# Attention and top-2 expert layer on eight cores: reordered opening, two key heads placed by other engines, a re-slotted router, and expert biases in one pass

### What is the reference?

```python
# per batch: T = 512 tokens, C = 128 channels, 16 heads of 8 channels
q, k, v = x @ Wq.T + bq, x @ Wk.T + bk, x @ Wv.T + bv
scores = einsum('bqhd,bkhd->bhqk', q, k) * attn_scale
out = softmax(where(mask, -inf, scores)) @ v            # chunked causal mask
x = layernorm(x + out @ Wo.T + bo)
probs = softmax(x @ Wg)                                 # 8 experts
top_vals, top_idx = top_k(probs, 2); top_vals /= top_vals.sum(-1)
scores = sum(onehot(top_idx) * top_vals)                # shares, 8 a token
h = relu(x @ W1[e] + b1[e])                             # hidden 256
y = sum_e(scores[e] * (h @ W2[e] + b2[e]))
out = layernorm(x + y)
```

### Which lines change?

The Sync queue places only head 3 of group 0; it issues the stack writes between the key placements of group 1. ScalarE no longer scales the queries of groups 2 and 3 before the first split but behind the placing of key head 0, and places key head 2; VectorE places key head 1 in one operation. GpSimd's zero fills move behind its splits. Ten warming products stand at the start in place of eight. In the router of batch 0 several stages are put one to three slots later, and six hidden layers in place of five come before the end of attention. The biases go through one f32r pass, with their high and low parts and those of the shares stacked in two zeroed tiles, built by ScalarE and VectorE; the products come later in the plan.

```diff
-BEFORE_END = (89, 92, 94, 95, 95)
+BEFORE_END = (88, 90, 91, 94, 95, 95)
-PLACED_ON_SCALAR = (0, 1)
+PLACED_BY_DMA = 3
-WARM_UPS = 8
+WARM_UPS = 10
...
+    put(90, "bias_rows")
...
-            (82, ("first_scaled", 0)), (77, ("first_scaled", 1)), (83, ("rows_T",)),
-            (83, ("copy_rows",)), (82, ("split_rows",)), (86, ("logits",)), (85, ("copy_logits",)),
-            (87, ("logits_T",)), (87, ("less_max",)), (87, ("exp_logits",)), (87, ("find_top",)),
-            (89, ("place_shares",)), (91, ("weights_T",)), (91, ("copy_weights",)), (89, ("spread",))))
+            (82, ("first_scaled", 0)), (77, ("first_scaled", 1)), (84, ("rows_T",)),
+            (84, ("copy_rows",)), (82, ("split_rows",)), (86, ("logits",)), (87, ("copy_logits",)),
+            (89, ("logits_T",)), (87, ("less_max",)), (90, ("exp_logits",)), (87, ("find_top",)),
+            (89, ("place_shares",)), (93, ("weights_T",)), (93, ("copy_weights",)), (89, ("spread",)),
+            (94, ("share_high",)), (94, ("share_low",))))
...
-    put(s + 4, "biases_out", 0)
+    put(s + 10, "biases_out", 0)
...
+            (s + 30, ("share_high",)), (s + 32, ("share_low",))))
...
-    put(s + 40, "biases_out", 1)
+    put(s + 50, "biases_out", 1)
...
-            for g in range(STACKED_GROUPS):
-                place_keys(g)
-            for w in (1, 0):
-                write_stack(0, w)
+            place_keys(0, PLACED_BY_DMA)
+            place_keys(1, 0)
+            write_stack(0, 1, (0, 1))
+            place_keys(1, 1)
+            write_stack(0, 1, (2,))
+            write_stack(0, 0)
+            place_keys(1, 2)
+            place_keys(1, 3)
...
             pool.wait_ge(own_copied, 2)
-            G.memset(queries[DATA:P, STACKED_GROUPS:NG, :].bitcast(F32), 0.0).then_inc(queries_zeroed, 1)
-            pool.wait_ge(queries_zeroed, 1)
-            G.memset(lgT[:, :], 0.0).then_inc(lgT_set, 1)
-            pool.wait_ge(lgT_set, 1)
-            G.memset(queries[DATA:P, NG:B * NG, :].bitcast(F32), 0.0).then_inc(queries_zeroed, 1)
-            pool.wait_ge(queries_zeroed, 2)
...
             for w in (1, 0):
                 split_own(0, w)
+            pool.wait_ge(own_low_done, 2)
+            G.memset(queries[DATA:P, STACKED_GROUPS:NG, :].bitcast(F32), 0.0).then_inc(queries_zeroed, 1)
+            pool.wait_ge(queries_zeroed, 1)
+            G.memset(share_rows[:, :].bitcast(F32), 0.0)
+            G.memset(b2_rows[:, :].bitcast(F32), 0.0).then_inc(rows_zeroed, 1)
+            G.memset(lgT[:, :], 0.0).then_inc(lgT_set, 1)
+            pool.wait_ge(lgT_set, 1)
+            G.memset(queries[DATA:P, NG:B * NG, :].bitcast(F32), 0.0).then_inc(queries_zeroed, 1)
+            pool.wait_ge(queries_zeroed, 2)
...
             def biases_out(b):
-                pe.wait_ge(packed_loaded, 16)
-                pe.wait_ge(scT_copied, b + 1)
+                pe.wait_ge(b2_rows_set, 2)
+                pe.wait_ge(share_rows_done, b + 1)
                 for half in range(2):
                     at = slice(half * T // 2, (half + 1) * T // 2)
-                    mm = nc.tensor.matmul(y_half(b, half), packed[0:E, B2:B2 + C], scT[:, b, at], start=False, stop=False)
+                    mm = nc.tensor.matmul(y_half(b, half), b2_rows[:, :], share_rows[:, at], start=False, stop=False)
+                mm.then_inc(biases_done, 1)
...
-            for g in range(1, NG):
-                scale_queries(g)
+            scale_queries(1)
...
+            def share_high(b):
+                act.wait_ge(scT_copied, b + 1)
+                act.wait_ge(rows_zeroed, 1)
+                if b:
+
+                    act.wait_ge(biases_done, b)
+                for at in (0, ROWS):
+                    A(share_rows[at:at + E, :], scT[:, b, :], ACT.Identity).then_inc(share_high_done, 1)
...
-            for n in range(2 * STACKED_GROUPS):
-                if n == 2:
-
-                    act.wait_ge(*stacked(0))
-                    act.wait_ge(row_of_set, 1)
-                    act.wait_ge(keys_zeroed[0], ZERO_STEPS[0])
-                    for j in PLACED_ON_SCALAR:
-                        A(k_head[:, j, :], high[:, KEYS[0], :].bitcast(F32), ACT.Identity,
-                          bias=one_rows[:, j:j + 1], scale=row_of[:, j:j + 1]).then_inc(keys_in[j], 16)
-                high_qk(n)
+            def place_keys(j):
+
+                act.wait_ge(*stacked(0))
+                act.wait_ge(row_of_set, 1)
+                act.wait_ge(keys_zeroed[0], 1)
+                A(k_head[:, j, :], high[:, KEYS[0], :].bitcast(F32), ACT.Identity,
+                  bias=one_rows[:, j:j + 1], scale=row_of[:, j:j + 1]).then_inc(keys_in[j], 16)
+
+            high_qk(0)
+            high_qk(1)
+            place_keys(0)
+            scale_queries(2)
+            scale_queries(3)
+            place_keys(2)
+            high_qk(2)
+            high_qk(3)
...
-            V.tensor_copy(k_head[:, 2:GH, :], one_rows[:, 2:GH].unsqueeze(2).broadcast_to([P, 2, T])).then_inc(keys_zeroed[0], 1)
+            j = PLACED_BY_DMA
+            V.tensor_copy(k_head[:, j, :], one_rows[:, j:j + 1].broadcast_to([P, T])).then_inc(keys_zeroed[0], 1)
...
+            def bias_rows():
+
+                dve.wait_ge(packed_loaded, 16)
+                dve.wait_ge(rows_zeroed, 1)
+                b2 = packed[0:E, B2:B2 + C]
+                link(V.tensor_copy(b2_rows[0:E, :], b2))
+                V.tensor_tensor(b2_rows[ROWS:ROWS + E, :], b2, b2_rows[0:E, :].bitcast(F32), ALU.subtract).then_inc(b2_rows_set, 1)
+                V.tensor_copy(b2_rows[2 * ROWS:2 * ROWS + E, :], b2).then_inc(b2_rows_set, 1)
+
+            def share_low(b):
+
+                dve.wait_ge(share_high_done, 2 * b + 1)
+                V.tensor_tensor(share_rows[2 * ROWS:2 * ROWS + E, :], scT[:, b, :], share_rows[0:E, :].bitcast(F32),
+                                ALU.subtract).then_inc(share_rows_done, 1)
...
             stack_qk(0)
             stack_qk(1)
+            dve.wait_ge(stack_done, 1)
+            V.tensor_scalar(k_head[:, 1, :], high[:, KEYS[0], :].bitcast(F32), row_of[:, 1:2], one_rows[:, 1:2],
+                            ALU.mult, ALU.add).then_inc(keys_in[1], 16)
```

More of the change, by code:

```diff
@@ L172, in plan @@
             (s + 23, ("logits_T",)), (s + 23, ("less_max",)), (s + 23, ("exp_logits",)), (s + 23, ("find_top",)),
-            (s + 25, ("place_shares",)), (s + 28, ("weights_T",)), (s + 28, ("copy_weights",)), (s + 28, ("spread",))))
+            (s + 25, ("place_shares",)), (s + 28, ("weights_T",)), (s + 28, ("copy_weights",)), (s + 28, ("spread",)),
+            (s + 30, ("share_high",)), (s + 32, ("share_low",))))
     first_hidden = [*BEFORE_END, *range(s + 5, s + 5 + 2 * (HU - len(BEFORE_END)), 2)]
@@ L270, in moe_attention_kernel @@
         scT = sb("scT", [E, B, T])
+        share_rows = sb("share_rows", [P, T], F32R)
+        b2_rows = sb("b2_rows", [P, C], F32R)
         sbc = sb("sbc", [P, E, T])
@@ L383, in moe_attention_kernel @@
         scT_copied = sem("scT_copied")
+        rows_zeroed = sem("rows_zeroed")
+        b2_rows_set = sem("b2_rows_set")
+        share_high_done = sem("share_high_done")
+        share_rows_done = sem("share_rows_done")
+        biases_done = sem("biases_done")
         h_done = sem("h_done")
@@ L420, in turn_bank, with y_bank @@
             return (M, ST[1] if b == B - 1 else M)[half]
+        def y_bank(b):
             return (("Y", Y), ("ST0", ST[0]))[b]
@@ L496, in load_x, with place_keys, write_stack @@
                 sp.dma_start(x_tok[:, b], x_in[b]).then_inc(x_loaded[b], 16)
-            def place_keys(n):
-                g = n
-                sp.wait_ge(*stacked(2 * n))
+            def place_keys(g, j):
+                sp.wait_ge(*stacked(2 * g))
                 sp.wait_ge(keys_zeroed[g], ZERO_STEPS[g])
[L503 to L511, removed]
+                r, h = rows_of(j), GH * g + j
+                sp.dma_start(k_head[r, h, :].bitcast(F32), high[r, KEYS[g], :].bitcast(F32)).then_inc(keys_in[h], 16)
+            def write_stack(b, w, parts=range(SPLIT)):
+                for n in parts:
+                    s = sorted(range(SPLIT), key=lambda s: s == 2 - w)[n]
                     part, ready = ((own_high, own_high_done), (own_low, own_low_done))[int(s == 2 - w)]
@@ L1126, in second_scaled @@
                     ins.then_inc(out_act_done, 1)
-            stages = {"first_scaled": first_scaled, "split_own": split_own, "put_rows": put_rows, "place_v": place_v, "split_high": split_high,
+            stages = {"share_high": share_high, "first_scaled": first_scaled, "split_own": split_own, "put_rows": put_rows, "place_v": place_v, "split_high": split_high,
                       "copy_pv": copy_pv, "copy_oT": copy_oT, "copy_rows": copy_rows, "copy_logits": copy_logits,
@@ L1343, in second_scaled @@
                 scaled(1, last_tiles(1), out_sb, out_done, range(NT // 2, NT))
```

(2 more changed lines are left out.)

### Where does the old version spend its time?

One profiled execution on the slowest core, in us unless ns is written; L12 is line 12 of the kernel. 1 busy time (PEld: TensorE's weight loads), 2 busy tenths in 40 slices (PEclk: granted clock), 3 DMA queues, 4 the chain that ended last, 5 costly groups with the idle time before them and its releaser, 6 DMA issues.

```text
span 174.0 us, 2915 instructions; the slowest of 8 cores (171.4 to 174.0 us)
## 1 busy us (share of the span) xinstructions
PE 153.0 (88%) x893; PEld 105.5 (61%) x893; DVE 110.7 (64%) x430; ACT 103.7 (60%) x203; POOL 57.4 (33%) x109
## 2 busy tenths in 40 slices
PE   6849989899989999788995879989999999999980
PEld 5548767566665656646663446537656656888850
DVE  5666988988788989485993250544844709844323
ACT  8687779667788766634766678213575445353211
POOL 7679408613448575130356113000300002200011
PEclk9987999999999999999999999999999999999998
DMA  1460585989519130000000001334400044470001
GB/s 32 152 145 11 170 251 165 309 209 240 150 25 265 46 93 0 0 0 4 0 2 0 0 4 38 100 122 152 80 0 0 2 97 146 140 167 0 0 0 60
DMA packets 8415, 14.69 MB, mean 84 GB/s; under 512 B 1456, under 2 KB 2736, under 8 KB 8144
## 3 DMA queue, kind: packets, MB, share of 16 engines
q1 hardware_dynamic: 8400, 14.51, 29.8%
HBM read 10.51 MB, written 3.70 MB: 82 GB/s over the span
## 4 chain that ended last, share of the span: by engine, by line
PE 62%; DVE 12%; ACT 7%; DMA 6%; issue 4%; POOL 1%; POOLq 0%; DVEq 0%; ACTq 0%
PE ps L888 10%; PE ps L785 9%; PE ps L756 8%; PE ps L800 7%; PE ps L914 7%; PE ps L919 6%; DMA sbc<-shares 6%; DVE ps L1207 5%; PE ps L730 3%; ACT queries L1046 2%; PE ps L926 1%; ACT probs L1056 1%; PE ps L739 1%; PE ps L841 1%; PE ps L769 1%
## 5 line engine op out<-in xcount | busy, mean ns | idle before, releaser
L1207 DVE CUSTOM_DVE_ANT_0 ps<-ps,neg 128x512 f32<-128x512 f32 (+3 forms) x128 | 59.4, 521 | 13.5 <-PE ps L756 13.3
L1056 ACT ACTIVATE probs<-ps 128x512 f32<-128x512 f32 (+1 forms) x96 | 45.7, 530 | 19.4 <-PE ps L785 19.3
L785 PE MATMUL ps<-queries,k_head 128*128 128x512 f32 (+3 forms) x128 | 38.1, 347 | 2.9 <-ACT queries L1046 2.9
L756 PE MATMUL ps<-k_head,queries 128*128 128x512 f32 (+3 forms) x128 | 37.8, 339 | 2.3 <-ACT k_head L1139 2.3
L631 POOL TENSOR_SCALAR_AFFINE_SELECT probs<-probs 128x128 f32<-128x128 f32 x64 | 24.7, 406 | 45.1 <-ACT probs L1056 37.0
L1096 ACT ACTIVATE hs<-ps,packed 128x512 f32<-128x512 f32 x32 | 22.0, 687 | 24.9 <-PE ps L888 24.6
L1316 DVE TENSOR_TENSOR hs<-hs,sbc 128x512 f32<-128x512 f32 x32 | 21.3, 688 | 24.4 <-DMA sbc<-shares 15.8
L785 PEld LDWEIGHTS ps<-queries,k_head 128*128 128x128 f32 x128 | 23.5, 188 | 17.7 <-ACT probs L1056 10.8
L666 POOL TENSOR_TENSOR rstd<-ve,minus_half 128x2 f32<-128x2 f32 (+1 forms) x6 | 6.0, 1005 | 57.4 <-DVE ve L1328 42.3
L756 PEld LDWEIGHTS ps<-k_head,queries 128*128 128x128 f32 x128 | 22.6, 194 | 3.9 <-DVE queries L1196 2.7
L800 PE MATMUL ps<-probs,v_aug 128*32 128x512 f32 (+3 forms) x256 | 23.2, 443 | 0.4 <-POOL probs L631 0.4
(11 more groups left out here) (140 smaller groups left out, 182.1 us busy)
## 6 DMA issues: line engine op xcount, KB each, us to landing
sbc<-shares SPq DMA_DIRECT2D x16, 256.0 KB, 3.9
stacks<-y1h SPq DMA_DIRECT2D x8, 256.0 KB, 3.5
k_head<-stacks SPq DMA_DIRECT2D x24, 48.0 KB
queries<-stacks SPq DMA_DIRECT2D x6, 192.0 KB, 3.3
stacks<-y1l SPq DMA_DIRECT2D x4, 256.0 KB, 4.0
sbc<-w_in SPq DMA_DIRECT2D x1, 1024.0 KB, 9.3
w<-w_in SPq DMA_DIRECT2D x1, 1024.0 KB, 5.8
wqk<-wqk_in SPq DMA_DIRECT2D x4, 128.0 KB, 3.2
```

Source lines behind the costliest of these rows:

```text
L756: mm = nc.tensor.matmul(max_bank(n)[1][:, at:at + P * (i + 1)], queries[:, NG * b + g, P * i:P * i + P], k_head[:, h, 0:P * (i + 1)], star ...
L785: mm = nc.tensor.matmul(score_bank(n)[:, at:at + T - P * i], k_head[:, GH * g + j, P * i:P * i + P], queries[:, NG * b + g, P * i:T], star ...
L1056: A(probs[:, gg % 2, j, at:at + width], score_bank(n)[:, 0:width], ACT.Exp).then_inc(exp_done, 1)
L1207: ins = V.tensor_tensor_reduce(scores, scores, neg[:, T - P * (i + 1):T], 1.0, MASKED, ALU.add, ALU.max, smax[:, GH * g + j, i:i + 1])
```

### How fast was the old version?

| what | value |
|---|---|
| median of 3 runs (lowest, highest) | 176.44 us (175.0, 178.12) |
| the profiled execution: time, span of its slowest core | 175.71 us, 174.0 us |
| spans of the 8 cores | 171.4 to 174.0 us |
| busy share: TensorE, VectorE, ScalarE, GpSimd | 88%, 64%, 60%, 33% |
| chain that ended last: PE, DVE, ACT, DMA, issue | 62%, 12%, 7%, 6%, 4% |
| warming products (L954), 15 in all | 542 ns a product on average |
| weighing of a hidden tile on VectorE (L1316) | 688 ns |
| transfer of shares to all partitions in the chain | 6% of the span |

### What was expected?

VectorE's pace was to bound the opening, batch 0's shares the stretch behind attention, then TensorE: -1.6 + 1.0 + 0.7 - 0.7 - 0.7 + 0.3 = -1.0 us, so 175.4 us, range 172.4 to 177.6.

### What happened to the run time?

The edit cost 1.2% of the run time.

| | before | after |
|---|---|---|
| median of the runs (lowest, highest) | 176.07 us (175.0, 178.12) | 177.72 us (177.47, 178.93) |
| ratio, 95% interval | | 1.0119 [1.0071, 1.0167] |
| spans of the 8 cores, profiled execution | 171.4 to 174.0 us | 170.8 to 176.1 us |
| median span of all cores over the runs | 172.9 us | 172.8 us |
| slowest core, median over the runs | 174.1 us | 176.05 us |

The change made the kernel 1.2% slower. Ratios and spans over the runs leave out executions in which one die lagged at a lower clock, or which took over 1.5% more than the fastest of the same kernel. The spans over the runs are those of four executions after and of 23 executions of the kernel before, taken beside the first experiments. The typical core did not become slower, 172.8 us beside 172.9 us. The slowest of eight did.

The account below looks back on a forecast made before the run.

Parts of the forecast that it names:

- the shares: Batch 0's router: copying logits and shares and the exponential two or three slots later makes the time 1.0 us later.
- one more weighing: VectorE before batch 1's normalising: the sixth hidden tile is now weighed ahead of it, 0.7 us more.
- the opening: Start up to the first score: 1.3 us from moved scalings, 0.8 from smoother waits, less 0.5 for warming: 1.6 us earlier.
- Behind the turn: After batch 1's normalising TensorE bounds: hidden layer -0.7 us, batch 1's bias pass -0.7, batch 0's bias products +0.3.
- The other side: Batch 0's shares come 3 us later in place of 1.0, behind ScalarE's work; opening's gain lost, about 178.0 us.

Follow-up runs that it names:

- the first experiments: First follow-up runs, each changing the kernel after in one place; the first told puts eight warming products ahead of batch 1's transposes, ratio 1.0011.

### Why was the prediction wrong?

It forecast 175.4 us, a little faster; measured were 177.72 us beside 176.07 us, a ratio of 1.0119 [1.0071, 1.0167].

**The main cause of the loss** is TensorE's clock behind a wait that the change made longer. Where batch 1's attention ends, TensorE transposes its normalised outputs, and VectorE normalises them only after it has weighed batch 0's hidden tiles with shares that arrive by transfers. TensorE's idle time ahead of this turn rose from 0.17 us on average over the cores (1.17 us at most) to 2.34 us (3.60 us at most). On the three cores that waited longest, 2.60 to 3.60 us, the granted clock fell to half, and from the turn to the end they took 56.85 to 58.15 us where the other five took about 55.45 us. Since the slowest of eight cores counts, one such core sets the time. With eight products that compute nothing on TensorE in this wait, and the turn on core 0 as late as without them (117.98 us), that core's clock stayed up and it ended at 173.4 us in place of 176.1 us. The ratio to the kernel before was 1.0011 [0.9975, 1.0048] in place of 1.0119 over six of ten executions, while the median of all ten, 176.84 us beside 175.8 us, gives back about half of the loss: so half of it or more came back through the clock alone. With the two weighings moved behind the normalising, so that TensorE waited 0.52 us at most, the ratio was 0.9841 [0.9801, 0.9880]. The Trainium skill, page "TensorE: Matmul & The Clock Gate", section "HAM oscillation — how this bites in real kernels", tells of such falls in a loop that waits for transfers: TensorE falls to half rate in the wait, and the work behind starts slow; the trace agrees, with 0.85 and then 0.50 inside the wait, and 0.50 until 123 us on core 0. On core 6 the clock was still 1.00 when the wait of 3.60 us ended at 118.12 us, and fell between 119 and 120 us.

**The step that failed** is the one that priced the wait. The prediction had the shares later by 1.0 us and one more weighing by 0.7 us, and saw that TensorE waits for the normalising until the turn. It counted that only as a shift of the turn, and took the work behind it at full clock, a gain of 1.1 us. The shift came out right, by luck: the turn starts at 116.81 us on average after and 116.80 us before, where the sum had +0.1 us (-1.6 + 1.0 + 0.7), but the opening gave 0.2 us and not 1.6. And the path was that of core 0: before, TensorE waited for the normalising on cores 0 and 1 alone, while on the other six its own work reached up to the turn, so that a normalising that came 1.0 us later (its first product at 115.62 us in place of 114.65 us on average) did not move the mean turn. What was not counted is that a turn at the same time, with less work ahead of it (done at 114.5 us in place of 116.6 us on average), means a longer idle stretch, and what the clock's fall costs: 1.4 to 2.7 us on a core.

**The opening** was mis-sized: 1.6 us were forecast, and the first score product starts at 21.05 us on average over the cores, before at 21.25 us, so 0.2 us. The first row maximum did come 0.9 us earlier on average (10.68 us in place of 11.55), and most of that was lost again. One reason is the chain behind the moved scalings: on core 0 GpSimd waited 4.43 us for them, TensorE 0.66 us for GpSimd, and VectorE 0.91 us for TensorE; cores 3, 5 and 7, where VectorE had no such wait before, have one of 0.88 to 0.89 us now. Another is that the rows came from core 0 alone, which was one of the two late ones before: the first score product started at 22.36 and 22.49 us on cores 0 and 1 (granted clock 0.80 and 0.83 between 9 and 14 us) and at 20.56 to 21.18 us on the other six. The change took those two falls of the clock away and gave the other cores little. What the two additional warming products alone cost was not tried; on core 0 the warming products ended at 6.16 us in place of 5.30, and the projection that the first split needs ended at 7.78 us in place of 6.94.

**The shares** were copied at 103.74 us on average both before and after, so they did come later, by the 0.2 us that the opening gave. The more telling measure is against attention: they are copied 2.85 us before the last exponential starts, in place of 3.88 us, as the later slots let scores go first. Together with the additional weighing (0.6 us) and slightly longer transfers (0.4 us), the first product of the normalising starts 9.0 us behind the last exponential in place of 7.0 us. With the router's stages alone put back in their old slots the ratio was 0.9924 [0.9883, 0.9964] and TensorE waited 0.13 us on average; with five hidden layers in place of six ahead of attention's end, and the new slots kept, it was 0.9998 [0.9954, 1.0043] and the wait 0.87 us. With both put back, and the bias products still moved away, no core waited and the ratio was 0.9964. So it takes both to make the wait as long as it was.

**Behind the turn** the terms were -0.7 us for one hidden layer fewer, -0.7 us for batch 1's bias products in one pass, and +0.3 us for batch 0's, together -1.1 us. The five cores whose clock stayed up took 0.75 us less than before, so the direction was right and the size a little too large; batch 1's bias products fell from 1.13 to 0.40 us.

**The other side** was named as shares that come 3 us later, with 178.0 us. The time was close to that by chance: the shares were not that late, and the clock was the way.

### What carries over to other kernels?

Read a wait of the engine that sets the pace twice: once for its length, and once for the clock that comes behind it. Work that is taken out of a stretch in which TensorE then waits is not gained, and where the longer wait brings the clock down, what stands behind it takes longer too (56.85 to 58.15 us here on three cores, 56.2 us before). Where the slowest of several cores counts, look at each core's clock by stage and not at one core's. VectorE takes its instructions in order, so a step that others wait for belongs ahead of those that wait for a transfer: moving two weighings behind the normalising was worth 2.8% here (0.9841 beside 1.0119). The Trainium skill, page "TensorE: Matmul & The Clock Gate", section "Architectural detail: the array is 16× 32×32, not 1× 128×128", says that VectorE's queue is strictly first in, first out; the run with the two weighings moved agrees.

### What did the runs show of the hardware that was not expected?

The same program ends 5.3 us apart on the cores of one chip (170.8 to 176.1 us): the three cores on which the clock fell where batch 1's attention ends had the longest idle times there, and these go back to the transfers of the shares, whose third one is first used 10.5 to 11.7 us after the copy on these three and 9.2 to 10.0 us after it on the other five. Why they take longer on some cores was not tried. Once fallen, the clock stayed at half for some 5 us of uninterrupted products on core 0 (118 to 123 us) and some 3 us on core 4 (117.25 to 120 us). So a wait of 3.32 us cost a further 2.7 us on core 0 (58.15 - 55.45), and one of 2.60 us a further 1.4 us on core 4 (56.85 - 55.45).
